# Weighted row sums of a 0/1 incidence: one VectorE instruction per piece in place of a GpSimd product and a ScalarE sum

## What was changed

The products with w and their sums leave GpSimd and ScalarE. VectorE does both in one instruction per piece, `scalar_tensor_tensor` with `accum_out`, one piece behind `make_h`. The product itself goes to a new scratch tile and isn't read. The staging slots are no longer used for products, so VectorE's waits for them in the loop fall away.

```diff
@@ buffers and signals
+        products = sb("products", HALF)
-        weighed = Signal(sem("weighed"), NAT)
         weight_summed = Signal(sem("weight_summed"), NAT)
@@ ScalarE
-            def sum_weight(k):
-                act.wait_ge(weighed.sem, weighed.at(NAT[k]))
-                nc.scalar.activation(weighed_in(k), weighed_in(k), ACT.Copy, accum_out=weight_of[:, NT * (k % 2) + k // 2:NT * (k % 2) + k // 2 + 1])\
-                    .then_inc(weight_summed.sem, weight_summed.one(NAT[k]))
-
...
-            sum_weight(0)
-            utile(0)
-            utile(1)
-            sum_weight(1)
-            utile(2)
-            for k in range(2, WEIGHED_FIRST - 1):
-                sum_weight(k)
-            utile(3)
+            for i in range(4):
+                utile(i)
             root(("x2", (0, 1)))
             utile(4)
-            sum_weight(WEIGHED_FIRST - 1)
             for g in PAIRS:
                 x2(g)
-                for k in WEIGHED_WITH[g][:1]:
-                    sum_weight(k)
                 if g + 1 in PAIRS:
                     root(("x2", (2 * g + 2, 2 * g + 3)))
-                    for k in WEIGHED_WITH[g][1:]:
-                        sum_weight(k)
...
@@ VectorE
+            def weigh(k):
+
+                n, e = NAT[k]
+                dve.wait_ge(h_made.sem, h_made.at(NAT[k]))
+                if k:
+                    dve.wait_ge(weight_summed.sem, weight_summed.at(NAT[k - 1]))
+                nc.vector.scalar_tensor_tensor(out=products[:], in0=slab[:, N * n + HALF * e:N * n + HALF * (e + 1)].bitcast(F32), scalar=1.0, in1=w_row[:, HALF * e:HALF * (e + 1)],
+                                               op0=ALU.mult, op1=ALU.mult, accum_out=weight_of[:, NT * e + n:NT * e + n + 1]).then_inc(weight_summed.sem, weight_summed.one(NAT[k]))
+
             dve.wait_ge(counted.sem, counted.at(NT - 1))
             for k, (n, e) in enumerate(NAT):
 
-                held = [i for i in range(WEIGHED_IN_SPARE) if weighed_slot(i) - SLOTS == k - 2 * NT + SLOTS]
-                if held:
-                    dve.wait_ge(weight_summed.sem, weight_summed.at(NAT[held[-1]]))
                 make_h(n, e)
+                if k == 0:
+                    dve.wait_ge(w_in, 16)
+                if k:
+                    weigh(k - 1)
                 if k == 4:
                     u_split(0)
                     u_split(1)
...
+            weigh(2 * NT - 1)
             for g in (2, 3):
                 x2_sum(g)
...
-            dve.wait_ge(weighed.sem, weighed.at(NAT[-1]))
+            dve.wait_ge(weight_summed.sem, weight_summed.at(NAT[-1]))
             make_ht(1)
@@ GpSimd
-            def weigh(k):
...
-                nc.gpsimd.tensor_tensor(weighed_in(k), slab[:, N * n + HALF * e:N * n + HALF * (e + 1)].bitcast(F32), w_row[:, HALF * e:HALF * (e + 1)], ALU.mult)\
-                    .then_inc(weighed.sem, weighed.one(NAT[k]))
-
-            for k in range(WEIGHED_FIRST):
-                weigh(k)
             for g in PAIRS:
                 apply_tiles(("x2", (2 * g, 2 * g + 1)))
-                for k in WEIGHED_WITH[g]:
-                    weigh(k)
```

More of the change, by code:

```diff
@@ L46 @@
 EARLY_H = 2
-WEIGHED_IN_SPARE, WEIGHED_FIRST = 6, 7
 HTL_STAGES = range(HT_SLOTS * HALF // F, (HT_SLOTS + SLOTS) * HALF // F)
@@ L51 @@
 HTL_AGAIN = HTL_P_LO[-1] + 1
-WEIGHED_WITH = ((7, 8), (9, 10), (11, 12), (13, 14, 15))
 EPS_LN = 1e-5
@@ L371, in marks @@
             return y0[:, NT * F + HALF * m:NT * F + HALF * (m + 1)]
[L373 to L380, removed]
         def fmajor(t, h, f):
@@ L906, in _ @@
             edges("T")
-            for k in WEIGHED_WITH[-1][1:]:
-                sum_weight(k)
             for f in range(FC):
```

## The program it belongs to

```python
H = (adj != 0).astype(x.dtype)
w = adj.reshape(N, -1)[:, :C]                 # first row of adj
xw = jnp.einsum('ncd,hd->nch', x, W)
Dn = jnp.einsum('nce,ne->nc', H, w)           # the weighted row sums
Dn = jnp.where(Dn > 0, 1.0 / Dn, 0.0)
Be = H.sum(axis=1)
Be = jnp.where(Be > 0, 1.0 / Be, 0.0)
m = Be[:, :, None] * jnp.einsum('nce,nch->neh', H, xw)
out = Dn[:, :, None] * jnp.einsum('nce,neh->nch', H, m)
return out + b                                # applied twice, with relu and layer norm between
```

## Baseline

| | before |
|---|---|
| span of the profiled execution, slowest core | 280.0 us (cores 277.5 to 280.0) |
| TensorE busy | 252.2 us (90%) |
| VectorE busy | 182.6 us (65%) |
| ScalarE busy | 103.2 us (37%) |
| GpSimd busy | 90.8 us (32%) |
| chain that ended last | PE 57%, DVE 27%, ACT 4%, DMA 4%, issue 3%, POOL 2% |

### Profiler output for the unedited kernel

The page is one execution under the profiler, slowest core; times in us unless marked ns, Lnnn a source line. Parts: engine busy times, 40 slices in busy tenths (PEclk is TensorE's granted clock), DMA queues, the critical chain, the costliest instruction groups (busy, mean ns, idle before and its releaser), DMA issues.

```text
span 280.0 us, 4283 instructions; the slowest of 8 cores (277.5 to 280.0 us)
## 1 busy us (share of the span) xinstructions
PE 252.2 (90%) x1608; PEld 231.0 (82%) x1608; DVE 182.6 (65%) x409; ACT 103.2 (37%) x235; POOL 90.8 (32%) x90
## 2 busy tenths in 40 slices
PE   3599974898898798799999999999999999999993
PEld 3599973887578697688889999998888988899993
DVE  2379999878899998777798608797604511132434
ACT  4385237618463336341355312311205712140000
POOL 0079991050874687600123312022740000000120
PEclk9999996699999799799999999999999999999999
DMA  6999992400048500000000000000000000000112
GB/s 154 218 225 265 298 250 101 138 0 2 0 107 163 146 1 0 2 0 0 0 4 0 2 1 2 0 2 0 0 0 2 0 0 2 0 0 2 39 40 75
DMA packets 9653, 15.69 MB, mean 56 GB/s; under 512 B 1056, under 2 KB 3744, under 8 KB 9632
## 3 DMA queue, kind: packets, MB, share of 16 engines
q1 hardware_dynamic: 9632, 15.41, 20.9%
HBM read 14.36 MB, written 1.05 MB: 55 GB/s over the span
## 4 chain that ended last, share of the span: by engine, by line
PE 57%; DVE 27%; ACT 4%; DMA 4%; issue 3%; POOL 2%; SPq 1%; DVEq 0%; POOLq 0%; ACTq 0%
PE bank L492 51%; PE bank L681 5%; DVE A_lo L989 5%; DVE slab L1001 4%; DVE P_lo L979 4%; DMA spare<-adjT_dram 4%; DVE stats L1033 2%; POOL xres L1465 2%; DVE W_lo L1084 2%; DVE y L1140 2%; DVE Q_lo L981 1%; PE bank L657 1%; ACT y L824 1%; DVE ytmp L1192 1%; DVE y L1118 1%
## 5 line engine op out<-in xcount | busy, mean ns | idle before, releaser
L1465 POOL TENSOR_SCALAR xres<-ytmp,negm,rstd 128x256 f32<-128x256 f32 x22 | 14.5, 668 | 89.7 <-DVE rstd L1057 89.7
L492 PE MATMUL bank<-A_hi,slab 128*128 128x512 f32 x128 | 39.7, 389 | 0.0
L492 PE MATMUL bank<-P_hi,slab 128*128 128x256 f32 x128 | 32.8, 294 | 3.5 <-DVE P_lo L979 3.5
L492 PE MATMUL bank<-P_lo,slab 128*128 128x256 f32 x128 | 32.4, 290 | 0.0
L492 PEld LDWEIGHTS bank<-P_hi,slab 128*128 128x128 f32 x128 | 25.6, 200 | 4.2 <-issue 4.2
L492 PE MATMUL bank<-W_hi,Q_hi 128*128 128x256 f32 x64 | 21.8, 341 | 7.4 <-DVE Q_lo L1092 4.5
L492 PEld LDWEIGHTS bank<-A_hi,slab 128*128 128x128 f32 x128 | 24.0, 188 | 4.9
L492 PE MATMUL bank<-P_hi,A_hi 128*128 128x256 f32 x64 | 20.2, 316 | 6.4 <-DVE A_lo L989 6.4
L492 PEld LDWEIGHTS bank<-P_lo,slab 128*128 128x128 f32 x128 | 25.7, 201 | 0.0
L770 ACT ACTIVATE std<-mv,eps 128x2 f32<-128x2 f32 (+2 forms) x24 | 7.1, 297 | 49.6 <-DVE mv L1043 49.6
L492 PE MATMUL bank<-A_lo,slab 128*128 128x512 f32 x64 | 24.9, 389 | 0.0
(11 more groups left out here) (157 smaller groups left out, 719.8 us busy)
## 6 DMA issues: line engine op xcount, KB each, us to landing
stage<-adj_dram SPq DMA_DIRECT2D x13, 256.0 KB, 3.9
w_stage<-weights_dram SPq DMA_DIRECT2D x9, 256.0 KB, 9.6
spare<-adjT_dram SPq DMA_DIRECT2D x8, 256.0 KB, 9.5
stage<-adjT_dram SPq DMA_DIRECT2D x8, 256.0 KB, 9.0
xres<-x_dram SPq DMA_DIRECT2D x1, 1024.0 KB, 14.5
stage<-xT_dram SPq DMA_DIRECT2D x3, 256.0 KB, 8.5
stage_more<-adj_dram SPq DMA_DIRECT2D x3, 256.0 KB, 4.2
out_dram<-xres SPq DMA_DIRECT2D x3, 256.0 KB, 2.2
```

Of the source, the lines that this page charges most:

```text
L492: mm = nc.tensor.matmul(o, s, v, start=(start and i == 0), stop=(stop and i == len(passes) - 1), skip_group_check=True)
L1465: ins = nc.gpsimd.tensor_scalar(d, s, negm[:, i + k:i + k + 1], rstd[:, i + k:i + k + 1], ALU.add, ALU.mult)
```

## Timing with the edit

Run time went down by 1.0%.

The kernel after takes 278.51 us (median of four runs, 278.37 to 278.67), the kernel before 281.61: ratio 0.9898, 95% interval 0.9882 to 0.9914. The time fell by 3.1 us. The profiled execution has a span of 276.9 us on its slowest core (275.0 to 276.9), against 277.5 to 280.0 before.

A forecast was written before the change was run, and what follows sets the result against it. TensorE bounds the kernel, fed by VectorE around T. About 11 us returned to VectorE against 10.9 to 12.5 added, with work moved so T ends about 1 us earlier, gave 280.6 us, range 278.6 to 283.2.

The forecast's parts named there:

- TensorE is fed by VectorE in this stretch: Between 75 and 125 us TensorE waits 6.7 us in six waits for low halves that VectorE writes.
- what is gained at the end of T is kept: All behind the end of T is paced by TensorE, so T's end about 1 us earlier is kept.
- The products slow VectorE: GpSimd's products seem to stretch VectorE's incidence pieces from 0.41 to 0.84 us, x2 low halves from 0.375 to 0.98.
- About 11 us come back: On VectorE, 6.9 us from pieces and 4.8 from low halves, 11.7; counted as 11, since GpSimd still normalizes x2.
- The fused instructions cost 10.9 us, and up to 1.6 more for readouts: Sixteen products with a sum on VectorE at 0.68 us each; a possible accumulator readout adds about 0.1 us each.
- VectorE's work hardly shrinks: VectorE's queue gets 11 us back against 12.5 added at worst; its work moves, and T ends about 1 us earlier.
- The splits of U and the x2 sums of tiles 4 to 7 start 2 to 3 us later: On VectorE, pieces of the first half get longer, so these splits and sums start 2 to 3 us later.
- The low halves of the last six tiles come 1.4 to 1.7 us sooner per pair: On VectorE, the last six x2 tiles' low halves, which release TensorE last, come 1.4 to 1.7 us sooner per pair.
- TensorE's last run of T becomes dense: TensorE's waits lie earlier and its last run of T is dense; no separate size given.
- The feared way to a slower kernel: Fused instruction takes 0.85 us or more with readout: VectorE has 14 us for 11 returned, late x2 sums stay late; 283.5 us.

## Looking back

### Why the prediction was right in its direction, and 2 us short in its size

The main cause of the measured gain is that GpSimd's sixteen products no longer collide with VectorE's instructions on the path to T = H^T x2. Leaving those products out, with every ScalarE sum kept and nothing put on VectorE, took the kernel to 0.9745 of its time; the sixteen fused instructions give 1.5% of that back (about 4.3 us, give or take 1.5), and 0.9898, 3.1 us less, is what is left. Putting the products back beside the fused instructions made it 288.93 us, 10.4 us (3.7%) over the kernel after. Most of the harm is done late: in the kernel without products, nine products from about 94 us on gave 280.47 us, the seven earlier ones 276.30. The forecast was 280.6 us; the measured median, 278.51, lies 0.1 us under the fast end of its range, 278.6 to 283.2.

Point by point:

- *TensorE is fed by VectorE in this stretch, and what is gained at the end of T is kept.* Right. On the slowest cores T ends at 117.39 us instead of 120.56, 3.17 us, and the median fell by 3.1.
- *The products slow VectorE: 0.84 against 0.41 us per piece, 0.98 against 0.375 per low half.* Right; the pieces went to 420 ns and the low halves to 417 ns (0.375 was half the span of two overlapping records, one of which lasts 0.417). With the products put back, a piece begun at 80.32 us beside a product ended at 81.83, 0.28 us behind the product, while subtractions that read a PSUM bank took 1.28 us a pair with GpSimd at work or without. The Trainium skill, "SBUF — State Buffer", section "Who interferes with whom", says that VectorE and GpSimd share one port pair as an exclusive lock, and that a VectorE instruction in a two-port mode contends with GpSimd for it, and so does one with two SBUF inputs when the GpSimd instruction reads SBUF. The traces agree: slowed were the fast one-source pieces (0.41 us for 512 columns, where a two-source instruction takes 0.68) and the low halves, whose two inputs lie in SBUF, and not the subtractions from PSUM.
- *About 11 us come back.* Undersized. Pieces and low halves returned 12.9 - 6.6 = 6.3 and 7.5 - 3.0 = 4.5 us, 10.8 together. Not counted were the four small instructions that negate the means of x2, 2.3 us before and 0.7 after (one of them took 1.19 us for 128x2 elements). That makes 12.4 us up to the last low halves.
- *The fused instructions cost 10.9 us, and up to 1.6 more for readouts.* Oversized. The duration of one is 0.684 us, as the nearest row said, but in a full queue the next begins after 0.61 us, with the readout (0.08 us) inside that. So 16 x 0.61 = 9.8 us. A queue is to be summed by starts, not by durations: the piece of 0.41 us likewise holds it for 0.33 or so.
- *VectorE's work hardly shrinks, 11 us returned against 10.9 to 12.5 added, and the end of T comes about 1 us earlier.* This is the step that missed in size. With the two sums above it is 12.4 - 9.8 = 2.6 us less for VectorE's queue; the last low halves were done 2.2 us earlier (112.85 against 115.08) and T ended 3.2 us earlier.
- *The splits of U and the x2 sums of tiles 4 to 7 start 2 to 3 us later.* Half right. The sums of tiles 4 and 5 do, by 2.3 us; those of tiles 6 and 7 start at 106.36 against 105.49, 0.9 us later. The first splits of U came 0.9 us earlier (82.48 against 83.42), the last two 0.6 and 1.4 us later, and TensorE's wait for one of them grew to 3.6 us.
- *The low halves of the last six tiles come 1.4 to 1.7 us sooner per pair.* Right for each pair's own time: 2.16, 2.13 and 2.47 us became 0.74, 0.74 and 0.76. The first of these pairs still ends 0.9 us later (105.73 against 104.85), since its gain went to fused instructions, the second 0.5 us and the third 2.2 us earlier. But after the change these last two no longer release TensorE: its last wait ends at 105.55, and from there it is busy with 96 matmuls up to the end of T.
- *TensorE's last run of T becomes dense.* Right, but I gave it no price, and a part of the gain lies there, in the clock. Before, TensorE waited about 0.84 and 0.94 us just ahead of its last 30 matmuls of T; they took 5.3 us on four cores, the slowest among them, and 3.8 us on the other four. After, 96 matmuls in a row took 11.85 us, 0.123 us each, on seven cores, and the eighth ran dense as well. On the slowest core the 3.17 us are the earlier start of those last matmuls (115.22 to about 113.7, that is 117.39 less 30 x 0.123) and the 1.6 us that they were shorter. Averaged over the eight cores, T ends 2.5 us earlier (118.95 to 116.49), and the spans fell by the same 2.5 us (278.45 to 275.93): the slowest core gained more than the mean, and before the change it was one of those with the low clock.

The windows of before and then after on the slowest core (busy us and instructions of TensorE, weight loads, VectorE, ScalarE, GpSimd; then the granted clock) show the same:

```profile
110.00:116.00 6.00, 4.22 (x31) 3.87 (x31) 4.50 (x11) 2.36 (x7) 4.96 (x5) 0.94 0.00 0
116.00:124.00 8.00, 8.00 (x44) 7.39 (x44) 5.39 (x14) 4.59 (x12) 0.20 (x1) 0.83 0.01 2
```

```profile
110.00:116.00 6.00, 6.00 (x52) 6.00 (x51) 2.19 (x10) 2.20 (x7) 1.09 (x2) 1.00 0.01 3
116.00:124.00 8.00, 8.00 (x42) 6.85 (x41) 6.77 (x23) 2.04 (x5) 0.00 (x0) 1.00 0.00 0
```

A granted clock of 0.83 over 8 us is part of the stretch at 1.2 GHz and the rest at 2.4. What lowers the clock is not shown. All eight cores had the same two waits and only four the low clock. In the profiled executions with such a wait right ahead of the last 30 matmuls (before, the sums left out, the late products alone, the products put back) 10 of 32 cores ran them slowly; in those with a dense run (after, no products, the early products alone) none of 24 did. No run changed the clock by itself, and on the four cores that ran them fast before, T still ended 2.0 us earlier on average.

The feared way to a slower kernel needed 0.85 us per fused instruction. It has 0.68 without a neighbour on GpSimd, and 0.77 on average with the products put back.

ScalarE's part is small at most: with its sums alone left out the kernel took 280.79 us, 0.2% less than before.

### What to carry to other kernels

Work given to an idle GpSimd isn't free when it reads SBUF beside a busy VectorE: compare the mean duration of VectorE's one-source and two-SBUF-source instructions in stretches with and without GpSimd, and charge the difference to the GpSimd instruction before deciding where it should run. What counts is where it collides: here seven products, most of them beside early pieces, moved the end of T by 2.5 us, nine later ones by 6.8 us. Early on VectorE would else have waited for loads, so if such work must stay on GpSimd, it belongs where VectorE has slack. Sum a queue by the distance of its starts, and count the small instructions in it too, as each can wait for a whole neighbour.

### What the runs showed of the hardware that was not expected

- A VectorE instruction of two elements per partition is held as long as a large one. This is a negation of the means (128x2) before the change, beside a product from 92.11 to 93.38 us:

```profile
92.22 1.19 DVE L1047 TENSOR_SCALAR negm<-mv 128x2 f32<-128x2 f32 x1
```

It took 1.19 us, against 0.17 with GpSimd idle.

- GpSimd is slowed as well. With pieces and fused instructions dense on VectorE, GpSimd's eight normalizations of x2 averaged 895 ns against 672 before; one pair took 2.61 us where the undisturbed pairs take 1.09:

```profile
100.58 2.61 POOL L1447 TENSOR_SCALAR xres<-ytmp,negm,rstd 128x256 f32<-128x256 f32 x2 [3.22 <-DVE rstd L1028]
106.60 1.09 POOL L1447 TENSOR_SCALAR xres<-ytmp,negm,rstd 128x256 f32<-128x256 f32 x2 [3.40 <-DVE rstd L1028]
```

- The accumulator's readout on VectorE is an instruction of its own in the trace (81 ns) and adds next to nothing to the distance of starts: 0.61 us with it, against 0.60 for a subtraction of the same size and duration without one (87.85 to 88.45 us, before the change).
